# Gates of a metaformer block by exp and ln instead of tanh, on one Trainium2 core

## The diff under test

The gates become exp(-ln(1 + exp(-z))), all from the table natural_log_exp_and_others, so two of the table changes go. The rest channels' gate is taken for both pairs at once right after the first key, and its product moves from VectorE to GpSimd. The attended channels' gate is three ScalarE passes with a clamp (ZC) on VectorE ahead of them. The first pair's softmax over experts takes ScalarE's Exp of its logits, ahead of the second pair's deviation; the second pair keeps its way by tanh. On TensorE the rest projection of the first pair moves ahead of the second attention, and the second projection behind the first pair's variance.

```diff
# gpsimd
-            nc.gpsimd.tensor_scalar(half_b[:, :], bias[:, :, 2:3].rearrange("p j o -> p (j o)"), 0.5, None,
-                                    ALU.mult).then_inc(S["half_ok"], STREAMS)
+            for j in range(STREAMS):
+                pool.wait_ge(S["th2_ok"], 3)
+                nc.gpsimd.tensor_tensor(Y2[:, j, :], TH2[:, j, :], XN[:, j, :], ALU.mult).then_inc(S["y2_ok"], 1)
# scalar
-            nc.scalar.preload_act_table_set("exp_and_others")
+            for step in ((XN, ACT.Exp, 0.0, -1.0), (TH2, ACT.Ln, 1.0, 1.0), (TH2, ACT.Exp, 0.0, -1.0)):
+                src, func, plus, times = step
+                if func == ACT.Ln:
+                    act.wait_ge(S["th2_ok"], 1)
+                elif src is TH2:
+                    act.wait_ge(S["th2_ok"], 2)
+                nc.scalar.activation(TH2[:, :, :], src[:, :, :], func, bias=plus, scale=times).then_inc(S["th2_ok"], 1)
...
             over_sum(0)
-            gate_of_rest(0)
-            pt_out(3)
-            act.wait_ge(S["half_ok"], STREAMS)
-
-            def tanh(j):
-                act.wait_ge(S["z1_ok"], j + 1)
-                nc.scalar.activation(TH1[top, j, :], Z1[top, j, :], ACT.Tanh, bias=half_b[top, j:j + 1],
-                                     scale=0.5).then_inc(S["th1_ok"], 1)
-
-            tanh(0)
-            gate_of_rest(1)
-            tanh(1)
-            act.wait_ge(S["prc_mm"], 1)
-            act.wait_ge(S["pbc_ok"], 1)
-            nc.scalar.activation(SQ[:, 0, :], front(0)[0][:, 0:N], ACT.Square, bias=pbc[:, :]).then_inc(S["sq20_ok"], 1)
-            nc.scalar.preload_act_table_set("natural_log_exp_and_others")
-            for j in range(STREAMS):
+
+            def power(j):
+                act.wait_ge(S["zc_ok"], j + 1)
+                nc.scalar.activation(TH1[top, j, :], ZC[top, j, :], ACT.Exp, scale=-1.0).then_inc(S[f"e{j}_ok"], 1)
+
+            def log(j):
+                act.wait_ge(S[f"e{j}_ok"], 1)
+                nc.scalar.activation(TH1[top, j, :], TH1[top, j, :], ACT.Ln, bias=1.0).then_inc(S[f"e{j}_ok"], 1)
+
+            def sigmoid(j):
+                act.wait_ge(S[f"e{j}_ok"], 2)
+                nc.scalar.activation(TH1[top, j, :], TH1[top, j, :], ACT.Exp, scale=-1.0).then_inc(S["th1_ok"], 1)
+
+            def deviation(j):
                 act.wait_ge(S["var2_mm"], j + 1)
                 nc.scalar.activation(LN[:, j, :], front(j)[1][:, 0:N], ACT.Ln, bias=EPS_T).then_inc(S["ln2_ok"], 1)
                 act.wait_ge(S["ln2_ok"], j + 1)
                 nc.scalar.activation(R[:, j, :], LN[:, j, :], ACT.Exp, scale=-0.5).then_inc(S["r2_ok"], 1)
+
+            power(0)
+            pt_out(3)
+            log(0)
+            sigmoid(0)
+            power(1)
+            act.wait_ge(S["prc_mm"], 1)
+            act.wait_ge(S["pbc_ok"], 1)
+            nc.scalar.activation(SQ[:, 0, :], front(0)[0][:, 0:N], ACT.Square, bias=pbc[:, :]).then_inc(S["sq20_ok"], 1)
+            log(1)
+            sigmoid(1)
+            deviation(0)
+            act.wait_ge(S["lg_ok"], 1)
+            nc.scalar.activation(ex[:, 0, :, :], lg[:, 0, :, :], ACT.Exp).then_inc(S["ex_ok"], 1)
+            deviation(1)
 
             nc.scalar.preload_act_table_set("gelu_and_others")
...
-            half_tanh(0)
             gelu(0, 1, 2, 3)
             half_tanh(1)
# vector: own loses its factor 1/2; rest(j) goes; shares(0) loses its three steps from the tanh
...
                 dve.wait_ge(S["z1_ok"], j + 1)
+                nc.vector.tensor_scalar(ZC[top, j, :], Z1[top, j, :], bias[top, j, 2:3], EXP_MIN, ALU.add,
+                                        ALU.max).then_inc(S["zc_ok"], 1)
                 nc.vector.tensor_scalar(Z[top, j, :], Z1[top, j, :], bias[top, j, 2:3], None, ALU.add).then_inc(S["z_ok"], 1)
...
-                nc.vector.scalar_tensor_tensor(Y1[top, j, :], TH1[top, j, :], 1.0, Z[top, j, :], ALU.add,
-                                               ALU.mult).then_inc(S["y1_ok"], 1)
+                nc.vector.tensor_tensor(Y1[top, j, :], TH1[top, j, :], Z[top, j, :], ALU.mult).then_inc(S["y1_ok"], 1)
# tensor
             over_sum(1)
+            project_rest(0)
             attend(1)
-            project_rest(0)
             project(0)
             gate_bias()
             project_rest(1)
+            plain_rest(0)
+            variance(0)
             project(1)
-            variance(0)
-            plain_rest(0)
             plain_rest(1)
             variance(1)
```

More of the change, by code:

```diff
@@ L39 @@
 ON_PE = (12, 13, 14, 15)
+EXP_MIN = -43.0
 COLS_A = {"wt": 3 * QK, "bw_row": 3 * QK, "rv_row": 3 * QK, "rv_col": 3, "bw_col": 3, "bb_col": 3, "rm_col": 3,
@@ L132, in build @@
         Z1 = sb("Z1", [P, STREAMS, N])
-        half_b = sb("half_b", [P, STREAMS])
+        ZC = sb("ZC", [P, STREAMS, N])
         Z = sb("Z", [P, STREAMS, N])
@@ L173, in build @@
         xc_mm sq_ok var_mm ln_ok r_ok xn_ok sumsq_ok vt_mm q_mm k_mm vt_ok mv_mm nvar_ok gln_ok rstd_ok shift_ok bias_ok
-        q_ok k0_ok k1_ok s_mm nmax_ok exp_ok rden_ok rd_mm rd_ok pt_mm pt_act pt_dve pbw_ok pbm_ok pwi_ok pwg_ok mean_ok pv_mm z1_ok half_ok z_ok th1_ok th2_ok y2_ok y1_ok
+        q_ok k0_ok k1_ok s_mm nmax_ok exp_ok rden_ok rd_mm rd_ok pt_mm pt_act pt_dve pbw_ok pbm_ok pwi_ok pwg_ok mean_ok pv_mm z1_ok zc_ok z_ok th1_ok e0_ok e1_ok th2_ok y2_ok y1_ok
         prc_mm sq20_ok xc1_ok sq21_ok var2_mm ln2_ok r2_ok tn_ok lg_mm lmax_ok lg_ok half_tanh below_ok above_ok ex_ok esum_ok rsum_ok prob_ok
@@ L400, in over_sum @@
                                      scale=rstd[top, j:j + 1]).then_inc(S["rd_ok"], 1)
-            def gate_of_rest(j):
-                nc.scalar.activation(TH2[:, j, :], XN[:, j, :], ACT.Tanh, scale=0.5).then_inc(S["th2_ok"], 1)
             exponentials(0)
@@ L482, in _ @@
             nc.vector.tensor_tensor(centre[:, :], ident[:, :], block_mean[:, :], ALU.subtract).then_inc(S["centre_ok"], 1)
-            nc.vector.tensor_scalar(own[:, ATT, :], group_mean[:, 0:P:C], QK * N / 2, None, ALU.mult).then_inc(S["own0_ok"], 1)
+            nc.vector.tensor_scalar(own[:, ATT, :], group_mean[:, 0:P:C], QK * N, None, ALU.mult).then_inc(S["own0_ok"], 1)
             dve.wait_ge(S["own0_ok"], 1)
-            nc.vector.scalar_tensor_tensor(own[:, OTHER, :], block_mean[:, 0:P:C], C / 2, own[:, ATT, :], ALU.mult,
+            nc.vector.scalar_tensor_tensor(own[:, OTHER, :], block_mean[:, 0:P:C], C, own[:, ATT, :], ALU.mult,
                                            ALU.subtract).then_inc(S["own_ok"], 1)
@@ L594, in pt_out @@
                                       front(j)[PT_BANK[i]][:, :]).then_inc(S["pt_dve"], 1)
[L597 to L600, removed]
             def attended(j):
@@ L628, in _ @@
             attended(0)
-            rest(0)
             over_sum_out(1)
@@ L632, in _ @@
             attended(1)
-            rest(1)
             silu(1)
@@ L662, in shares @@
             def shares(j):
[L664 to L671, removed]
+                if j == 1:
+                    from_tanh(j)
                 dve.wait_ge(S["ex_ok"], j + 1)
@@ L679, in shares, with from_tanh @@
                                         ALU.mult).then_inc(S["prob_ok"], 1)
+            def from_tanh(j):
+                dve.wait_ge(S["half_tanh"], 1)
+                nc.vector.tensor_scalar(below[:, j, :, :], half[:, j, :, :], -1.0, 1.0, ALU.mult, ALU.add).then_inc(
+                    S["below_ok"], 1)
+                dve.wait_ge(S["below_ok"], 1)
+                nc.vector.reciprocal(above[:, j, :, :], below[:, j, :, :]).then_inc(S["above_ok"], 1)
+                dve.wait_ge(S["above_ok"], 1)
+                nc.vector.scalar_tensor_tensor(ex[:, j, :, :], half[:, j, :, :], 1.0, above[:, j, :, :], ALU.add,
+                                               ALU.mult).then_inc(S["ex_ok"], 1)
             def routing(j):
```

## The program it belongs to

```python
def conv_ref(x):                        # x is normalised over its channels
    x1, x2 = x[:, :16], x[:, 16:]
    x1n = group_norm(x1)
    q, k, v = split(bn(einsum(x1n, qkv_w)))
    attn = softmax(einsum('bcn,bcm->bnm', q, k) * SCALE)
    x1o = einsum('bpm,bnm->bpn', v, attn)
    y = silu(concatenate([x1o, x2], axis=1))
    return bn(einsum(y, proj_w))
def ffn_ref(t):                         # t is normalised over its channels
    probs = softmax(t @ gate_w + gate_b)           # 8 experts
    cw = the two largest probs of each token, zero elsewhere
    return sum over e of cw[:, e] * (gelu(t @ W1[e] + b1[e]) @ W2[e] + b2[e])
x = x + conv_ref(ln_c(x))
x = x + ffn_ref(ln_t(x))
```

## Baseline

| quantity | value |
| --- | --- |
| time, median of 3 runs | 50.24 us |
| the profiled execution's own time | 50.42 us |
| its span in the trace | 48.7 us |
| TensorE busy | 43.7 us (90%) |
| VectorE busy | 31.9 us (65%) |
| ScalarE busy | 30.7 us (63%) |
| GpSimd busy | 14.7 us (30%) |
| chain that ended last, by engine | TensorE 59%, VectorE 22%, ScalarE 9% |

### One profiled run, no edit

One profiled execution on the slowest core, in us unless ns is written; L12 is line 12 of the kernel. 1 busy time (PEld: TensorE's weight loads), 2 busy tenths in 40 slices (PEclk: granted clock), 3 DMA queues, 4 the chain that ended last, 5 costly groups with the idle time before them and its releaser, 6 DMA issues.

```text
span 48.7 us, 898 instructions
## 1 busy us (share of the span) xinstructions
PE 43.7 (90%) x286; PEld 31.4 (64%) x286; DVE 31.9 (65%) x102; ACT 30.7 (63%) x73; POOL 14.7 (30%) x33
## 2 busy tenths in 40 slices
PE   3999994989998998999989999998999999999700
PEld 1898582867876855668668785465776866647300
DVE  2808806488989789791739987884578946845120
ACT  0904659899399927289779995989970599300000
POOL 3696000000640692000000005500078732578100
DMA  0297950000000000000000000004404989500002
GB/s 0 48 322 171 345 217 8 0 0 0 0 0 0 0 7 0 13 0 7 0 0 0 0 0 0 14 0 96 133 0 128 215 259 222 151 7 0 0 21 87
DMA packets 1700, 3.01 MB, mean 62 GB/s; under 512 B 256, under 2 KB 1056, under 8 KB 1696
## 3 DMA queue, kind: packets, MB, share of 16 engines
q1 hardware_dynamic: 1520, 2.82, 20.5%
q10 hardware_dynamic: 176, 0.14, 0.9%
HBM read 2.66 MB, written 0.29 MB: 61 GB/s over the span
## 4 chain that ended last, share of the span: by engine, by line
PE 59%; DVE 22%; ACT 9%; issue 3%; DVEq 0%
PE banks L994 15%; PE banks L943 6%; PE banks L765 5%; PE banks L852 4%; ACT PX L393 4%; PE banks L1001 4%; PE banks L834 4%; PE banks L773 4%; PE banks L785 4%; PE banks L860 3%; DVE Q L546 2%; DVE TN L645 2%; PE banks L876 2%; PE banks L776 2%; DVE rank L660 2%
## 5 line engine op out<-in xcount | busy, mean ns | idle before, releaser
L440 ACT ACTIVATE G<-banks,PB 128x512 f32<-128x512 f32 x16 | 9.7, 695 | 2.1 <-PE banks L943 2.1
L943 PE MATMUL banks<-TN,W 64*128 64x256 f32 x64 | 8.0, 389 | 0.0
L994 PE MATMUL banks<-G,W 128*64 128x256 f32 x64 | 7.3, 382 | 0.0
L706 DVE TENSOR_TENSOR T<-banks,CW 128x512 f32<-128x512 f32 x8 | 5.4, 690 | 2.0 <-PE banks L994 1.2
L943 PEld LDWEIGHTS banks<-TN,W 64*128 64x128 f32 x64 | 5.8, 186 | 1.2 <-issue 0.6
L994 PEld LDWEIGHTS banks<-G,W 128*64 128x64 f32 x64 | 4.9, 137 | 2.2 <-ACT G L440 0.3
L230 POOL TENSOR_TENSOR SUM<-T,SUM 128x256 f32<-128x256 f32 x6 | 4.4, 729 | 0.9
L393 ACT ACTIVATE PX<-banks,nmax 128x256 f32<-128x256 f32 x8 | 3.7, 483 | 0.8 <-DVE nmax L579 0.8
L236 POOL TENSOR_TENSOR diff<-lg 128x256 f32<-128x256 f32 x1 | 0.6, 612 | 11.1 <-DVE lg L655 11.1
L765 PEld LDWEIGHTS banks<-const-float32-0.0 128*128 128x128 f32 x14 | 3.1, 296 | 0.6 <-issue 0.4
L765 PE MATMUL banks<-const-float32-0.0 128*128 128x128 f32 x14 | 3.3, 390 | 0.0
(11 more groups left out here) (141 smaller groups left out, 88.3 us busy)
## 6 DMA issues: line engine op xcount, KB each, us to landing
CW<-cw_rows SPq DMA_DIRECT2D x4, 256.0 KB, 4.8
W<-in_w SPq DMA_DIRECT2D x1, 512.0 KB, 5.1
W<-in_w SPq DMA_DIRECT2D x1, 320.0 KB, 5.4
X<-in_x SPq DMA_DIRECT2D x2, 128.0 KB, 2.8
CW<-cw_rows SPq DMA_DIRECT2D x2, 128.0 KB, 3.1
out_y<-OUT SPq DMA_DIRECT2D x2, 128.0 KB, 2.1
PA<-in_pack_a ACTq DMA_DIRECT2D x1, 118.5 KB, 2.9
PB<-in_pack_b SPq DMA_DIRECT2D x1, 114.0 KB, 3.7
```

What stands on the lines that cost most here:

```text
L440: nc.scalar.activation(G[:, n, :].rearrange("p (i t) -> p i t", i=PAIR), hidden_out(n), ACT.Gelu, bias=b("b1")[:, STEPS[n][1]:STEPS[n][1] ...
L706: nc.vector.tensor_tensor(T[:, n:n + 2, :].rearrange("p e n -> p (e n)"), bank[Y_AT[n]][:, :], CW[:, j, e:e + 2, :].rearrange("p e n -> p ...
L943: last = nc.tensor.matmul(hidden_out(m)[:, i, :], W1[rows_of(i), STEPS[m][1], :], TN[rows_of(i), j, :], start=True, stop=True)
L994: last = nc.tensor.matmul(expert_out(n)[rows_of(i), :], W2[:, e, :], G[:, n, i * N:(i + 1) * N], start=True, stop=True)
```

## On the chip

New time over old: 1.0433, so slower.

The changed kernel takes 51.99 us, median of four runs (51.92 to 52.45), against 50.23 us (49.72 to 51.63): slower, with a ratio of 1.0433 and a 95% interval of 1.0324 to 1.0542.

A forecast was written before the change was run, and what follows sets the result against it. It took the kernel as bound by order, a chain of waits through first logits, VectorE's routing and second half tanh, not throughput. What follows the half tanh shifts whole: 50.24 + 1.8, about 52.0 us, range 50.8 to 53.2.

The forecast's parts named there:

- the two removed table loads gain little: On ScalarE: the front load was followed by idle time, the other ended as the variance ScalarE needed arrived.
- the last copy of the transposed attention (PT) slips behind the first pair's gate: On ScalarE: copy waits behind a pass needing the first clamp, slips some 0.6 us; second pair's product 20.36 to about 20.95.
- the way from that product to XC: Product, clamp, three ScalarE passes, square and silu, about 0.42 us each; second projection near 23.75, XC near 24.2 instead of 22.92.
- What hangs on the way to XC: First pair's TN 1.0 us later, near 25.15; second half tanh near 31.5 instead of 29.54, called 1.9 later; total plus 1.8.
- From the first logits to the half tanh: Logits end near 26.9; ScalarE's exp and second deviation about 1.0 us, table load 1.28, four GELUs 2.40; half tanh near 31.5.
- TN waits for XC and its square: VectorE does XC and its square, 0.48 us and about as much, ahead of the first pair's TN.
- VectorE's saved 0.7 us is lost in the wait for the half tanh: VectorE saves 0.7 us in the first softmax, but then waits for the second half tanh, so nothing is gained.

## Review

### Why the prediction was right, and where its terms were off

The forecast was 52.0 us, slower; 51.99 us were measured. The main cause of the loss is the attended channels' gate: one tanh became three passes one behind the other, and the second pair's projection, and behind it the first pair's TN, wait for it. Two kernels that differ in nothing else show it: with the old orders of the last PT copy and of TensorE's projections put back, and the second deviation ahead of the exp of the first logits, taking the ln and the second exp out moved the time from 51.63 to 50.23 us, and the second half tanh (ScalarE's step for the second pair's routing weights) by 1.48 us. In the changed kernel as it stands, taking them out brought the half tanh forward by 0.76 us only, as TensorE's changed order then held the second projection behind the first pair's variance.

The second cause is the order on ScalarE: the second deviation, and so the GELU table load, stood behind the exp of the first logits. Moving the deviation ahead brought the half tanh forward by 0.72 us, with three passes and with one. The medians fell by 0.12 and 0.21 us, less than single runs scatter, so that this cause is shown in the traces and its worth in time is not.

Times inside traces count here from the first exponential of the scores, as the start before it varies. Counted so, the half tanh came 2.26 us later with the change. Moving the deviation took 0.72 us off, putting the old orders back with the three passes kept added 0.19, and taking the two passes out took off 1.48; 0.25 us were left.

- That the two removed table loads gain little held. With the wide passes in the first load's place ScalarE still waited 0.23 us for the scores' maxima (0.77 us with the load); the other load had ended as its operand arrived. With two loads fewer, one pass and the old orders back, the kernel was no faster than the old one. The Trainium skill's page "ScalarE: Activation LUTs", section "What ACT_TABLE_LOAD costs", gives about 1283 ns for a load; the trace agrees, with 1.28 us. A narrow pass of the gate took 0.40 to 0.42 us. The same section of the Trainium skill gives 186 ns + 0.833 ns per element for a pass with immediate scale and bias, by which 256 elements are an estimate of 399 ns; the trace agrees. By that rule, splitting a gate into three passes pays the fixed part three times.
- That the last copy of the transposed attention (PT) slips behind the first pair's gate and takes the second pair's product along by some 0.6 us held: 0.57 us. But the copy is not all of it. Put back ahead of the first gate, with the three passes kept, it brought the product forward by only 0.18 us, because VectorE then waited 0.82 us for the first pair's gate ahead of it. With one pass and the copy left behind the gate, the product stayed where it was; only both together brought it back to within 0.01 us of the old kernel.
- The step that was too small is the way from that product to XC (the second pair's projection as VectorE takes it from TensorE). The forecast gave XC 1.3 us of delay; it was 1.76. From product to XC 3.75 us passed where the forecast had 3.25. Its seven steps of about 0.42 us make 2.94 us, which is what passed; it had added 2.80. From the start of the second projection to XC it allowed 0.45 us, and 0.81 passed: the projection took 0.43 us in the old kernel's stream of matmuls and 0.71 here, as TensorE had stood idle for 0.32 us before it, and the way on to VectorE took 0.10.

The second projection on the chain of the kernel before, then after:

```profile
22.38 0.43 PE banks L876 x2
```

```profile
23.21 0.71 PE banks L890 x2
```

The page "TensorE: Matmul & The Clock Gate" of the Trainium skill, section "Step-by-step: what each phase is for", says that an isolated matmul cannot hide its drain, while those in a stream hide it behind the next. The trace agrees in kind: 0.71 us alone against 0.43 in the stream.

- What hangs on the way to XC was too small alike: TN 1.41 us later where 1.0 us was forecast, the half tanh 2.26 where 1.9, the last result 2.42 where 1.8. The forecast's own figures for the half tanh, 31.5 and 29.54 us, are 1.96 us apart; it wrote 1.9 and added 1.8. From the first logits to the half tanh it had 4.6 us, and 4.58 passed. That TN waits for XC and its square held: with TN put ahead of them it started 1.02 us earlier, as the reciprocal deviation that it needs ended. Behind the half tanh 0.16 us more passed, for which there was no term; there VectorE waited 0.95 us for the routing weights from DRAM, 0.71 in the old kernel.
- That VectorE's saved 0.7 us is lost in the wait for the half tanh held: 0.90 us of wait in the changed kernel, 0.29 in the old one, and 1.29 us with one pass and the old orders.
- That the total came out within 0.01 us is luck, as the path was longer than its sum. The profiled executions differ by 2.03 us: 2.42 us from the first exponential on, less 0.66 us by which the changed kernel's trace reached that exponential earlier, and 0.27 us outside the span, for which the forecast had no term. The medians differ by 1.76 us, as the profiled execution of the changed kernel was 0.46 us above its median and that of the old kernel 0.19 us above.

What stays open is how the time outside the span came to be 0.25 to 0.3 us longer in every run of the kernels with the change. It is the larger part of some 0.4 us by which the kernel with one pass, the deviation moved and the old orders still takes longer than the old one (ratio 1.0084, 1.0038 to 1.013); its trace is only 0.07 us behind from the first exponential to the last result. And with TN ahead of the square the trace was 0.71 us shorter behind the first exponential, but the median, 52.07 us, did not fall.

### What to carry to other kernels

A table load that ends while its engine waits for its operand is free, as both were here; before it is bought off with further passes, look at whether those passes stand on the chain that the next stage waits for. In engines that run in program order, ask for each late operand what stands behind it without needing it: here the first pair's TN stood behind the second pair's square, and the second pair's deviation behind the first pair's exp. Cost a matmul that starts on an idle TensorE by its whole duration, not by its share of a stream: here 0.71 and not 0.43 us.

### What the runs showed of the hardware

The start of the kernel was not as steady as its rows suggest. The same four matmuls on the same shapes took different times in different traces, ahead of anything that the change touches. TensorE in the kernel before, and in the kernel with one pass and the old orders:

```profile
3.66 2.03 PE L773 MATMUL banks<-X,centre 128*128 128x256 f32 x4
5.49 1.75 PE L776 MATMUL banks<-SQ,block_mean 128*128 128x256 f32 x4
```

```profile
3.66 1.33 PE L783 MATMUL banks<-X,centre 128*128 128x256 f32 x4
5.03 1.13 PE L786 MATMUL banks<-SQ,block_mean 128*128 128x256 f32 x4
```

The records show a granted clock of 1.000, the upper of its two levels, over both, so they do not tell why. The first score exponential started between 12.13 and 12.95 us in the eight traces, and with it everything behind moved. Late in the kernel, VectorE's wait for the routing weights from DRAM went from none to 0.98 us between kernels that do the same there. In the three traces with 0.94 us of it or more the chain that ended last ran through it, and from the second half tanh to the last result 16.64 to 16.68 us passed; in the other five it was 16.30 to 16.48.
